# Edge pass of a graph layer: segment numbers computed from tile numbers, a third penalty buffer, and the order of two VectorE steps

## What was changed

On ScalarE, the table of segments is no longer read. A segment number is computed where it is used, as (item - tile) & 511, by register arithmetic on the tile number. VectorE does the same for its messages, and loads six tile numbers at a time in place of four tiles and four segments. The mask that stood in `keep_asrc` falls away. The penalty rows get three buffers in place of two, and the DMA queue waits one group less for them; three small tensors move into free columns of `al`. On VectorE the message is issued ahead of `g_delta`, which waits for the new weights, instead of behind it.

```diff
@@ -47,7 +47,8 @@
 HR = 8 + H * (D + 1)
 HO = H * (D + 1)
 NM = 3
-CLEARS = 11
+CLEARS = 12
+NPEN = 3
 NDT = 4
 RING = 16
 RING_B = 7
@@ -155,6 +156,10 @@
         gbuf = al[:, NCH * H:RING_END].rearrange("p (c w) -> p c w", w=HR)
         idx = [sb(f"idx{q}", [128, 4 * G], I32, gather_mem) for q in range(NI)]
         ring = al[:, RING_AT:RING_END].rearrange("p (j w) -> p j w", w=HR)
+
+        def segment(n, t):
+
+            return nc.s_assert_within((n - t) & 511, 0, NS - 1, skip_runtime_bounds_check_because="an item is a step of one segment or of one tile")
 
         def slot(m):
 
@@ -253,7 +258,7 @@
         iota_n = sb("iota_n", [128, P], at=mem_e)
         spare = 0
         apad = [al[:, spare + 896 + 128 * q:spare + 1024 + 128 * q] for q in range(2)]
-        pen = [al[:, spare + 1408 + 129 * q:spare + 1408 + 129 * (q + 1)] for q in range(2)]
+        pen = [al[:, spare + 1408 + 129 * q:spare + 1408 + 129 * (q + 1)] for q in range(2)] + [sb("pen2", [128, 129], at=mem_e)]
         small = [al[:, spare + 128 * n + 32 * (n // 3):spare + 128 * (n + 1) + 32 * (n // 3)] for n in range(6)]
         dtile = [sb(f"dtile{q}", [128, 4], at=mem_e) for q in range(NDT)]
         dist = [sb(f"dist{q}", [128, 4, P], at=mem_e) for q in range(2)]
@@ -269,9 +274,9 @@
         fmax, smax = al[:, spare + 128:spare + 256], al[:, spare + 288:spare + 416]
         ends = [al[:, spare + 255 + a:spare + 288 + a] for a in range(2)]
         ex4 = small[4:6]
-        top = sb("top", [1, H], at=mem_e)
-        dl = sb("dl", [1, 2, H], at=mem_e)
-        fac = sb("fac", [P, H], at=mem_e)
+        top = al[0:1, spare + 800:spare + 800 + H]
+        dl = al[0:1, spare + 816:spare + 816 + 2 * H].rearrange("p (a h) -> p a h", a=2)
+        fac = al[0:P, spare + 840:spare + 840 + H]
         mem_e.close()
         gather_mem.close()
         acc = r1[0:P, 0:T * HO].rearrange("p (t c) -> p t c", t=T)
@@ -339,7 +344,7 @@
         item_in, oneh_t_ready, stepped, enc_ready = sems("item_in", EB), sem("oneh_t_ready"), sem("stepped"), sem("enc_ready")
         prod_ready, zeroed = sem("prod_ready"), sem("zeroed")
 
-        links_in, pen_in = sems("links_in"), sems("pen_in")
+        links_in, pen_in = sems("links_in"), sems("pen_in", NPEN)
         x_kept, x_local, ends_read, links_made, carry_read, x_dif, x_exp, ex_kept = (
             sem("x_kept"), sem("x_local"), sem("ends_read"), sem("links_made"), sem("carry_read"), sem("x_dif"), sem("x_exp"), sem("ex_kept"))
         dl_ready, fac_ready, acc_scaled = sem("dl_ready"), sem("fac_ready"), sem("acc_scaled")
@@ -425,11 +430,11 @@
                         sp.dma_start(link[g % 2][32 * a:32 * a + 1, :, :, at0:at0 + 4], links[ds(s[i], 1), 2 * a:2 * a + 2]).then_inc(links_in[g % 2], 16)
 
             def load_pen(g, s):
-                wait(sp, x_dif, g - 1)
+                wait(sp, x_dif, g - NPEN + 1)
                 for i in range(G):
                     for c in range(4):
                         row = 32 * c + H * i
-                        sp.dma_start(pen[g % 2][row:row + H, 1:128], pen_d[ds(s[i] * SE + 128 * c + 1, 127)].partition_broadcast(H)).then_inc(pen_in[g % 2], 16)
+                        sp.dma_start(pen[g % NPEN][row:row + H, 1:128], pen_d[ds(s[i] * SE + 128 * c + 1, 127)].partition_broadcast(H)).then_inc(pen_in[g % NPEN], 16)
 
             sp.wait_ge(fill_ready, 2)
             sp.dma_start(routed.rearrange("(t p) c -> p t c", p=128),
@@ -543,8 +548,9 @@
                 cleared[0] += 1
                 pool.wait_ge(zeroed, cleared[0])
 
+            for q in range(NPEN):
+                clear(pen[q][:, 0:129:128], 0.0)
             for q in range(2):
-                clear(pen[q][:, 0:129:128], 0.0)
                 clear(link[q][:, :, :, :], 0.0)
                 clear(link[q][:, 0, :, 0:1], -BIG)
             clear(tot[:, :, 16:17], -BIG)
@@ -765,7 +771,7 @@
 
             def keep_asrc(n, s):
                 i = n % G
-                act.wait_ge(rows_in, (s & 511) + 1)
+                act.wait_ge(rows_in, s + 1)
                 act.activation(apad[(n // G) % 2].rearrange("p (c i h) -> p c i h", c=4, i=G)[:, :, i, :], slot_of(s)[:, :, 0:H], ACT.Copy).then_inc(asrc_kept, 1)
 
             def m_dt(n, s, t):
@@ -810,14 +816,14 @@
             act.dma_start(tbase[:, :], io["tbase"]).then_inc(wb_in, 16)
             act.dma_start(iota_n[:, :], io["node_row"].partition_broadcast(128)).then_inc(wb_in, 16)
             load_tile(0)
-            s0, t0 = item_regs(act, 0, 0, EB), item_regs(act, 1, 0, EB)
+            t0 = item_regs(act, 1, 0, EB)
             for b in range(EB):
-                load_item(b, s0[b])
+                load_item(b, segment(b, t0[b]))
                 if b > 0:
                     next_tile(t0[b], t0[b - 1])
             act.wait_ge(wb_in, 16 * 12)
-            s_kept = [s0[3]] + list(s0[0:3])
-            s_next, t_next = item_regs(act, 0, EB - 1, EB), item_regs(act, 1, EB - 2, EB + 1)
+            t_kept = [t0[0], t0[0]] + list(t0[0:3])
+            t_next = item_regs(act, 1, EB - 2, EB + 1)
             for k in range(STEPS):
                 act.wait_ge(stepped, k + 1)
                 if (g := group_at(k, 6)) is not None:
@@ -829,21 +835,21 @@
                 if (g := group_at(k, 15)) is not None:
                     g_fac(g)
                 if 0 <= k - 1 < ITEMS:
-                    keep_asrc(k - 1, s_kept[k % G])
+                    keep_asrc(k - 1, segment(k - 1, t_kept[k % EB + 1]))
                 if 0 <= k - 12 < ITEMS:
-                    m_dt(k - 12, s_dt[k % G], t_dt[k % G])
+                    m_dt(k - 12, segment(k - 12, t_dt[k % G]), t_dt[k % G])
                 if 0 <= k - 13 < ITEMS:
                     m_oneh(k - 13)
                 if 0 < k < ITEMS - EB + 1:
                     b = k % EB
-                    load_item((b - 1) % EB, s_next[b])
+                    load_item((b - 1) % EB, segment(k + EB - 1, t_next[b + 1]))
                     next_tile(t_next[b + 1], t_next[b])
                 if k % EB == EB - 1:
-                    s_kept = s_next
+                    t_kept = t_next
                 if k % EB == EB - 1 and k + 1 < ITEMS:
-                    s_next, t_next = item_regs(act, 0, k + EB, EB), item_regs(act, 1, k - 1 + EB, EB + 1)
+                    t_next = item_regs(act, 1, k - 1 + EB, EB + 1)
                 if k % G == G - 1 and 0 <= k - 11 < ITEMS:
-                    s_dt, t_dt = item_regs(act, 0, k - 11), item_regs(act, 1, k - 11)
+                    t_dt = item_regs(act, 1, k - 11)
                 if (g := group_at(k, 11)) is not None:
                     g_exp(g)
 
@@ -1487,13 +1493,13 @@
                 return mark(v.scalar_tensor_tensor(xs[g % 2], xs[g % 2], 0.2, xs[g % 2], ALU.mult, ALU.max))
 
             def g_fmax(g, known):
-                v.wait_ge(pen_in[g % 2], 16 * 16 * (g // 2) + 16 * 16)
+                v.wait_ge(pen_in[g % NPEN], 16 * 16 * (g // NPEN) + 16 * 16)
                 v.wait_ge(own_step, known)
-                return mark(v.tensor_tensor_scan(fmax[:, :], pen[g % 2][:, 0:128], xs[g % 2], -BIG, ALU.add, ALU.max))
+                return mark(v.tensor_tensor_scan(fmax[:, :], pen[g % NPEN][:, 0:128], xs[g % 2], -BIG, ALU.add, ALU.max))
 
             def g_smax(g, known):
                 v.wait_ge(own_step, known)
-                v.tensor_tensor_scan(smax[:, ::-1], pen[g % 2][:, 1:129][:, ::-1], fmax[:, ::-1], -BIG, ALU.add, ALU.max).then_inc(x_local, 1)
+                v.tensor_tensor_scan(smax[:, ::-1], pen[g % NPEN][:, 1:129][:, ::-1], fmax[:, ::-1], -BIG, ALU.add, ALU.max).then_inc(x_local, 1)
 
             def g_ends(g):
 
@@ -1519,11 +1525,11 @@
 
             def g_fmax2(g):
                 v.wait_ge(carry_read, g + 1)
-                return mark(v.tensor_tensor_scan(exr[:, :], pen[g % 2][:, 0:128], xs[g % 2], carry[:, 0:1], ALU.add, ALU.max))
+                return mark(v.tensor_tensor_scan(exr[:, :], pen[g % NPEN][:, 0:128], xs[g % 2], carry[:, 0:1], ALU.add, ALU.max))
 
             def g_smax2(g, known):
                 v.wait_ge(own_step, known)
-                return mark(v.tensor_tensor_scan(smax2[:, ::-1], pen[g % 2][:, 1:129][:, ::-1], exr[:, ::-1], carry[:, 1:2], ALU.add, ALU.max))
+                return mark(v.tensor_tensor_scan(smax2[:, ::-1], pen[g % NPEN][:, 1:129][:, ::-1], exr[:, ::-1], carry[:, 1:2], ALU.add, ALU.max))
 
             def g_dif(g, known):
                 v.wait_ge(own_step, known)
@@ -1569,12 +1575,9 @@
                 if k % G == 0:
                     if k + 1 < ITEMS:
                         t_hot = item_regs(v, 1, k + 1, G)
-                    if k + G > LM and k - LM < ITEMS:
-                        m0 = max(0, k - LM)
-                        s_msg = item_regs(v, 0, m0)
-                    if k + G > LM + 2:
+                    if k + G > LM:
                         n0 = max(0, k - LM - 2)
-                        t_acc = item_regs(v, 1, n0)
```

(6 more changed lines are left out.)

## What the kernel has to compute

```python
h = (x @ W.T).reshape(n, H, D)            # n = 6250 nodes, 200000 edges sorted by dst
src, dst = (edge_index[0], edge_index[1])
h_src = h[src]
h_dst = h[dst]
alpha = jnp.einsum('ehd,hd->eh', h_src, a_src) + jnp.einsum('ehd,hd->eh', h_dst, a_dst)
enc = jax.nn.relu(edge_attr @ edge_W.T + edge_b).reshape(-1, H, D)
alpha = alpha + jnp.sum(enc * h_dst, axis=-1)
alpha = jnp.where(alpha >= 0, alpha, 0.2 * alpha)
amax = jax.ops.segment_max(alpha, dst, num_segments=n)
ex = jnp.exp(alpha - amax[dst])
denom = jax.ops.segment_sum(ex, dst, num_segments=n)
attn = ex / jnp.maximum(denom[dst], 1e-10)
out = jax.ops.segment_sum(h_src * attn[..., None], dst, num_segments=n)
...
x = x + out + bias + linear_attention_block(xn)
x = x + one_of_eight_experts(layernorm(x))
```

## Baseline

| | |
|---|---|
| time, median of 3 runs | 4068.47 us |
| the profiled execution | 4067.14 us, its span 4065.3 us |
| granted TensorE clock, mean | 0.957 |
| busy in the span | PE 3436.4, DVE 2552.1, ACT 2037.8, POOL 1894.7 us |
| busy in 1500 to 1700 us (200 us) | PE 178.55, DVE 158.76, ACT 133.50, POOL 146.44 us |
| busy in 2500 to 2700 us (200 us) | PE 174.97, DVE 153.00, ACT 128.12, POOL 132.63 us |
| chain that ended last, by engine | PE 33%, ACTq 21%, ACT 20%, issue 13%, DVE 4%, POOL 4% |

### One profiled run, no edit

How to read it: one execution, slowest core, us unless ns; L and a number is a source line. 1 busy time by engine, 2 the same in 40 slices (tenths; PEclk the granted TensorE clock), 3 DMA queues, 4 the chain that set the end, 5 groups by cost and what they waited for, 6 DMA issues and landing times.

```text
span 4065.3 us, 89355 instructions
## 1 busy us (share of the span) xinstructions
PE 3436.4 (85%) x22056; PEld 2370.1 (58%) x22057; DVE 2552.1 (63%) x6060; ACT 2037.8 (50%) x5653; POOL 1894.7 (47%) x1932
## 2 busy tenths in 40 slices
PE   4788899968888888888888888888888869909999
PEld 3447788844555555555555555555555548808888
DVE  4756655547777777777777777777777754411111
ACT  2312233325666666666666666666666644403332
POOL 3402000036777777777777666666666601051111
PEclk7899999989999999999999999999999989959999
DMA  4631011125555555555555555555544430021110
GB/s 150 208 127 49 24 34 33 36 74 124 132 132 135 138 136 141 138 136 136 135 136 134 130 131 130 131 129 130 129 128 127 124 126 28 25 70 32 38 36 25
DMA packets 331479, 422.49 MB, mean 104 GB/s; under 512 B 156282, under 2 KB 260475, under 8 KB 329624
## 3 DMA queue, kind: packets, MB, share of 16 engines
q0 software_dynamic: 86352, 241.03, 23.9%
q10 hardware_dynamic: 108338, 124.27, 10.0%
q1 hardware_dynamic: 136327, 51.97, 5.2%
HBM read 362.74 MB, written 55.13 MB: 103 GB/s over the span
## 4 chain that ended last, share of the span: by engine, by line
PE 33%; ACTq 21%; ACT 20%; issue 13%; DVE 4%; POOL 4%; DMA 4%; SPq 1%; DVEq 0%; POOLq 0%
ACT dist L780 10%; ACTq L749 7%; ACTq L364 7%; PE bank L1197 5%; PE bank L1209 5%; PE bank L1011 4%; PE bank L1156 4%; PE bank L1020 4%; ACT enc L763 4%; ACTq L747 3%; PE bank L1105 2%; POOL al L530 2%; ACT dtile L773 2%; POOL routed L583 1%; PE bank L923 1%
## 5 line engine op out<-in xcount | busy, mean ns | idle before, releaser
L530 POOL DMA_INDIRECT al<-h_tab,idx x1568 | 1659.9, 1059 | 906.8 <-issue 590.4
L763 ACT ACTIVATE enc<-bank,eb 128x512 f32<-128x512 f32 x880 | 555.2, 683 | 284.4 <-DVE prod L1475 123.2
L1046 PE MATMUL bank<-oneh_t,hbt 125*128 125x512 bf16 x2640 | 664.8, 389 | 27.2 <-DVE oneh_t L1468 9.7
L1105 PE MATMUL bank<-msg,oneh 128*125 128x264 f32 x2352 | 587.7, 393 | 69.3 <-DVE r L1561 66.8
L1475 DVE SCALAR_TENSOR_TENSOR prod<-enc,adst,bank 128x512 f32<-128x512 f32 x880 | 629.7, 735 | 10.6 <-PE bank L1036 9.5
L1105 PEld LDWEIGHTS bank<-msg,oneh 128*125 128x125 f32 x2352 | 439.7, 190 | 207.4 <-issue 104.8
L780 ACT ACTIVATE dist<-iota_n,dtile 128x125 f32<-128x125 f32 x1760 | 556.3, 394 | 0.5 <-PE bank L1105 0.5
L1046 PEld LDWEIGHTS bank<-oneh_t,hbt 125*128 x2640 | 235.8, 99 | 344.4 <-issue 154.0
L1068 PE MATMUL bank<-prod,hsel 128*32 128x128 f32 x7040 | 284.2, 279 | 122.9 <-issue 120.6
L1553 DVE TENSOR_TENSOR msg<-al 128x1056 f32<-128x1056 f32 x294 | 367.1, 1249 | 11.9 <-issue 5.8
L1068 PEld LDWEIGHTS bank<-prod,hsel 128*32 128x32 f32 x7040 | 170.1, 109 | 283.8 <-issue 277.6
(11 more groups left out here) (256 smaller groups left out, 5117.4 us busy)
## 6 DMA issues: line engine op xcount, KB each, us to landing
dstb<-dst ACTq DMA_DIRECT2D x440, 125.0 KB
al<-pen_d SPq DMA_DIRECT2D x1760, 4.0 KB
al<-h_tab,idx POOLq DMA_INDIRECT x1568
att<-attrx ACTq DMA_DIRECT2D x880, 24.0 KB
link<-links SPq DMA_DIRECT2D x880, 0.2 KB
attrx<-al ACTq DMA_DIRECT2D x8, 1176.0 KB, 12.3
hsplit<-hb POOLq DMA_DIRECT2D x25, 375.0 KB, 5.7
hbt<-hsplit ACTq DMA_DIRECT2D x50, 187.5 KB
```

The source lines that it names most:

```text
L530: pool.indirect_dma_start(slot(m)[:, c, :], None, h_tab, bass.IndirectOffsetOnAxis(ap=idx[g % NI][:, k:k + 1], axis=0)).then_inc(gathered[ ...
L763: m = act.activation(enc[n % 2][:, k, :], bank[k][:, :], ACT.Relu, bias=eb[:, k:k + 1])
L1046: pe.matmul(bank[2 + 2 * q + k][:, :], hbt[:, ds(t & (HT - 1), 1), a, k * 128:(k + 1) * 128].rearrange("p t c -> p (t c)"), oneh_t[q][:, : ...
L1105: m = pe.matmul(bank[6][0:P, 0:HO], oneh[n % NM][:, c, :], msg[n % NM][:, c, :], start=(c == 0), stop=(c == 3))
```

## On the chip

Faster: a run takes 0.85% less time than it did.

The changed kernel takes 4033.88 us (median of 8 runs, 4025.14 to 4035.17) against 4068.28 us for the kernel before on the same chip: 34.4 us less, ratio 0.9915 with a 95% interval of 0.9904 to 0.9926. So it is faster, clear of the noise, by 0.85%; the time is inside the range forecast, and the gain is 34.4 us where 74 us were expected. The profiled span is 4036.0 us against 4065.3 us. (The profiled execution of the changed kernel took 4037.82 us, some 4 us more than the median.)

The account below looks back on a forecast made before the run. ScalarE's sequencer was taken to set the edge pass's pace; 1.4 us saved less 0.5 to 0.9 us of arithmetic a group gave net 55 to 100 us. Taking 75 us off gave 3994 us, 8 in 10 between 3925 and 4060.

Parts of the forecast that it names:

- Term 1: ScalarE, edge pass: dropping the two segment loads saves about 1.11 + 0.31 = 1.4 us per group, 157 us over 110 groups.
- Term 2: ScalarE, before loads of dst and attributes: two to four added register instructions cost 0.5 to 0.9 us a group.
- Term 3: GpSimd's gathers in 1000 to 1800 us fill 744 of 800 us, so the dense early part gives at most 7%.
- What was said of VectorE and the third buffer: VectorE's dropped load and earlier message bring a few us at most; the third penalty buffer brings nothing.
- The feared case: ScalarE's loads: expression evaluated again for each of three, up to 2.2 us a group against 1.4 saved, some 4120 us.

## Review

### Why the prediction was wrong

The kernel became 34.4 us faster (ratio 0.9915, 0.9904 to 0.9926), where 74 us had been forecast. The direction and the mechanism were right: ScalarE's sequencer, not its datapath, set the pace of the later edge pass, and dropping register loads there shortened it. Two sizes and one limit were off.

**Main cause of the outcome.** ScalarE's dropped register loads made the edge pass faster: with ScalarE's part of the change alone the kernel took 4025.7 us, 40.5 us less than before. Two things kept that small. The segment arithmetic that replaced the loads stands on the same path, in front of the load of dst (the destination numbers of an item's edges), and takes back 0.20 us an item, 0.8 us a group; with it moved away from there the kernel took 3982.07 us, 84.2 us less than before. And GpSimd's gathers of table rows hold the first 40 of 110 groups of four items, where the change gained 0.03 us a group; with three gathers per segment in place of four in both kernels it gained 0.38 us a group there, and 51.9 us in all (4042.93 to 3991.04 us). So of the 40 us that are missing from the forecast some 23 us (74.5 less 51.9) go to the sizes of terms 1 and 2 below, and some 17 us (51.9 less 34.4) to term 3; the intervals leave some 5 us of play in this split.

**Term 1, what the dropped loads save.** Forecast as 1.11 + 0.31 = 1.42 us a group. The four register loads took 2.85 us, the two that stayed take 1.62 us (1.30 and 0.32): 1.23 us saved, 135 us over 110 groups. It was wrong to add up the durations of the dropped loads: two of the four were long, and when one of these went, the one that stayed grew from 1.12 to 1.30 us.

**Term 2, the arithmetic on the path.** Forecast as two to four register instructions of 0.06 us in front of the loads, 0.12 to 0.24 us an item, 0.5 to 0.9 us a group. Measured: three instructions more in front of each load of dst (0.067 us each), the distance between the one-hot matrix and that load 0.34 us in place of 0.14, so 0.8 us a group, at the dear end. Against 1.23 us this leaves 0.43 us, and the groups from the 40th on became 0.42 us shorter by the sum over their steps. The forecast net of 0.5 to 0.9 us was missed below its lower end: term 1 came out 0.19 us lower, and term 2 near its dear end. That the arithmetic issued while the Relu computes would be nearly hidden was right: when the two operations stood in front of the copy of the source terms in place of the loads, the steps without register loads came back to within 0.1 us of those before.

**Term 3, the gathers. This is the step that had the limit wrong.** I worked out from the time and number of the gathers that GpSimd was full for 744 of 800 us in the dense early part, and read it as "can give at most 7%". That bound is 1.5 us a group, more than the net of 0.5 to 0.9, so it took nothing off, and I took 75 us out of 55 to 100, a value near the middle. But GpSimd held groups there already: with one gather of four left out, and nothing else changed, the kernel before took 4042.93 us, 23.3 us less, and its first 40 groups 21.43 us in place of 22.13. ScalarE's waits for gathered rows (21.0 us from 1000 to 1800 us) and the gather's share of the chain of waits there (6.2%) were signs of it; they rose to 30.9 us and 17.7%, and the 40 groups gave 0.03 us each (0.31 us with ScalarE's part alone, where the gathers were shorter) in place of the 0.43 us that terms 1 and 2 leave. Had I left these groups out, the sum would have been 70 groups x 0.5 to 0.9 = 35 to 63 us, and with the measured 0.42 us it is 29 us. The two traces differ by 28.1 us between the first and the last group of the edge pass.

**What was said of VectorE and the third buffer.** That they bring little was right: all of the gain came with ScalarE's part alone. That they cost nothing is open. In five kernels with VectorE's new register loads a gather beside a message (VectorE's product of gathered rows and weights) took 1.247 to 1.292 us on average, and with the old loads 1.135 to 1.149 us in three kernels; the whole change took 34.4 us off, ScalarE's part alone 40.5 us, with intervals that just overlap. Neither the new order of message and weights nor the third buffer is needed for the longer gathers: with the order put back alone a gather beside a message took 1.247 us, and with two buffers put back alone 1.270 us. Whether the new register loads do it was not tried.

**The feared case.** That the expression would be evaluated again for each of the three loads, and the kernel end at 4120 us, did not come: for the three loads of an item the two ALU operations were issued once, 880 in all for 440 items, and the number was even kept for the copy of the source terms.

### What to carry to other kernels

Where a sequencer sets the pace, price every register instruction by the distance between the instructions around it (here 0.20 us for three), not by its own duration (0.12 us for the three), and move it to where the engine is busy anyway: in front of a copy that follows the Relu it cost less than 0.1 us a step, in front of a DMA issue it cost all of it. Before counting a gain, split the pass by density and ask at each part what else is nearly full there (GpSimd was, at 744 of 800 us); a part that another engine holds gives far less than its share, and a bound such as "at most 7%" says nothing while it is larger than the gain that is hoped for. And a register load taken out of a series can be worth less than its own row: here 1.23 us for rows of 1.42 us.

### What the runs showed of the hardware

- A gather (indirect DMA of 128 rows, 0.95 us on GpSimd) that starts while VectorE runs a TENSOR_TENSOR with both inputs in SBUF (the message, 1.25 us) and in its first 1.0 us ends about 0.82 us (median) after it, in all eight traces; one that starts 0.2 to 0.4 us behind the message's start takes 1.68 to 1.88 us. Beside the products, which read one input from PSUM, it keeps its 0.95 us. So where a gather falls within VectorE's message makes up to 1 us of its time, and the same 1568 gathers took 1659.9 us in one trace and 1719.6 us in the other, with 34 and 116 of them starting 0.2 to 0.4 us into a message.
- Of four register loads in a row on ScalarE (4, 5, 4 and 4 registers) the first two took 1.10 and 1.12 us and the others 0.31 us; of two (5 and 4 registers) the first took 1.30 and the second 0.32 us. These are medians over the pass of the kernel before and of the changed one.
- Three register instructions (two ALU operations and a move, 0.12 us by their own rows) put the DMA issue behind them off by 0.20 us: from the start of the one-hot matrix to that of the issue it is 0.34 us (median) in each of the five traces that have them there, and 0.14 us in each of the three that have not.
